# A gated layer on one core: fewer filler matmuls, and a variance pass put ahead of ScalarE's wait for the last probe

## The edit

The filler goes from 26 matmuls to 10. VectorE takes the means of x before it makes the last probe final, instead of after the first three comparisons. ScalarE runs the variance pass of batch 0 before it waits for the last probe, and then all its eight comparisons in a row; before, it ran three comparisons, the variance pass, and the other five.

```diff
-WARM = 26
+WARM = 10
...
-            act.wait_ge(probe_final, 1)
-            for t in SIGNED[0:3]:
-                sign_of(t)
             act.wait_ge(mean_x_set, 1)
             spreads_x(0)
-            for t in SIGNED[3:]:
+            act.wait_ge(probe_final, 1)
+            for t in SIGNED:
                 sign_of(t)
             spreads_x(1)
...
+            dve.wait_ge(base_mm, B)
+            V.tensor_scalar(minus_mean_x[:, :], base_ps[:, :, E], -1.0 / D, None, ALU.mult).then_inc(mean_x_set, 1)
             V.tensor_scalar(in_window[:, :], high[:, :, 1], float(KTH - WINDOW), None, ALU.is_ge)
             dve.drain()
             last_probe = probe[SEARCH % 2]
             V.copy_predicated(last_probe[:, :, 0], in_window[:, :], high[:, :, 0]).then_inc(probe_final, 1)
...
             for t in FLAGGED[0:3]:
                 take_out(t)
-            dve.wait_ge(base_mm, B)
-            V.tensor_scalar(minus_mean_x[:, :], base_ps[:, :, E], -1.0 / D, None, ALU.mult).then_inc(mean_x_set, 1)
```

## The program it belongs to

```python
def _L0_xattn_ref(h, adj_raw, Wq, Wk, gamma_raw):      # h: 4 x 512 x 128
    Q = (h @ Wq.T).reshape(b, n, H, d).transpose(0, 2, 1, 3)
    K = (h @ Wk.T).reshape(b, n, H, d).transpose(0, 2, 1, 3)
    sim = jnp.einsum('bhnd,bhmd->bnm', Q, K) / (jnp.sqrt(jnp.float32(d)) * H)
    k = max(1, int(n * TOP_K_RATIO))                   # 153 of 512
    topk_vals = jax.lax.top_k(sim, k)[0]
    threshold = topk_vals[:, :, -1:]
    sparse_mask = (sim >= threshold).astype(sim.dtype)
    A_learned = jax.nn.sigmoid(sim) * sparse_mask
    A_learned = (A_learned + jnp.swapaxes(A_learned, -1, -2)) * 0.5
    gamma = jax.nn.sigmoid(gamma_raw)
    return (1.0 - gamma) * adj_raw + gamma * A_learned
...
def _L0_ffn_ref(x, gate_w, w1, w2, w3):                # 8 experts, 2 per token, 512 -> 1024 -> 512
    probs = jax.nn.softmax(jnp.einsum('ti,ei->te', xt, gate_w), axis=-1)
    expert_weights, expert_indices = jax.lax.top_k(probs, NUM_ACT)
    expert_weights = expert_weights / expert_weights.sum(axis=-1, keepdims=True)
    x1 = jax.nn.silu(jnp.einsum('ti,eoi->teo', xt, w1))
    x3 = jnp.einsum('ti,eoi->teo', xt, w3)
    expert_outs_all = jnp.einsum('teo,eio->tei', x1 * x3, w2)
...
x = x + jnp.tanh(g_xattn[0]) * _L0_xattn_ref(ctx_512, _layernorm(x, axis=-1), ...)
x = x + jnp.tanh(g_ffn[0]) * _L0_ffn_ref(_layernorm(x, axis=-1), ...)
```

## Baseline

| | |
|---|---|
| time, median of 3 | 782.29 us (782.2 to 782.55) |
| profiled execution | 782.2 us, span 780.4 us |
| TensorE busy | 750.5 us (96%) |
| VectorE / ScalarE / GpSimd busy | 388.1 / 311.4 / 177.9 us |
| mean granted TensorE clock | 0.972 of full speed |
| filler matmuls, L597 | 26 matmuls in 52 records, 82.0 to 88.1 us |
| variance pass L908 | 16 tiles, 65.1 to 85.9 us |

### Its profile

The page is one execution under the profiler, slowest core; times in us unless marked ns, Lnnn a source line. Parts: engine busy times, 40 slices in busy tenths (PEclk is TensorE's granted clock), DMA queues, the critical chain, the costliest instruction groups (busy, mean ns, idle before and its releaser), DMA issues.

```text
span 780.4 us, 10724 instructions
## 1 busy us (share of the span) xinstructions
PE 750.5 (96%) x3451; PEld 584.6 (75%) x3453; DVE 388.1 (50%) x963; ACT 311.4 (40%) x513; POOL 177.9 (23%) x230
## 2 busy tenths in 40 slices
PE   7699998899999999999999999999999999999995
PEld 3594644677888888888888888888888888888884
DVE  3788789863842247223652283224623652283222
ACT  4797575311721246222641181224522631171221
POOL 3204817941112211111111112111111111112111
PEclk9758999999999999999999999999999999999998
DMA  8952356442561227411371155121821461111121
GB/s 314 408 231 109 139 185 231 166 149 82 149 228 27 41 34 280 104 27 27 118 259 27 27 185 194 39 37 31 311 66 27 126 251 27 27 27 32 38 38 28
DMA packets 23103, 94.53 MB, mean 121 GB/s; under 512 B 4336, under 2 KB 4592, under 8 KB 19248
## 3 DMA queue, kind: packets, MB, share of 16 engines
q1 hardware_dynamic: 14496, 70.54, 24.0%
q0 software_dynamic: 8448, 23.81, 14.2%
q10 hardware_dynamic: 144, 0.00, 0.0%
HBM read 74.02 MB, written 20.33 MB: 121 GB/s over the span
## 4 chain that ended last, share of the span: by engine, by line
issue 69%; DVE 10%; POOL 8%; PE 8%; POOLq 3%; DVEq 1%; DMA 1%; ACT 0%; SPq 0%
POOL out L491 5%; DVE front L1045 2%; POOL xtile L452 2%; PE bank L562 1%; PE bank L609 1%; POOLq L488 1%; POOLq L298 1%; PE bank L618 1%; PE bank L535 1%; PE bank L597 1%; DVE scratch L1020 1%; DVE w_lo L1222 1%; PE bank L607 1%; PE bank L525 1%; DMA front<-ctxT 1%
## 5 line engine op out<-in xcount | busy, mean ns | idle before, releaser
L664 PE MATMUL bank<-w_hi,xT_hi 128*128 128x512 f32 x560 | 224.9, 402 | 0.6 <-DVE xT_lo L1390 0.6
L665 PE MATMUL bank<-w_hi,xT_lo 128*128 128x512 f32 x560 | 221.5, 396 | 0.0
L666 PE MATMUL bank<-w_lo,xT_hi 128*128 128x512 f32 x560 | 221.4, 395 | 0.0
L957 ACT ACTIVATE act_g<-bank 128x512 f32<-128x512 f32 x70 | 41.7, 596 | 286.9 <-PE bank L666 286.9
L666 PEld LDWEIGHTS bank<-w_lo,xT_hi 128*128 128x128 f32 x560 | 105.4, 188 | 25.5
L664 PEld LDWEIGHTS bank<-w_hi,xT_hi 128*128 128x128 f32 x560 | 105.6, 189 | 24.9 <-issue 0.8
L665 PEld LDWEIGHTS bank<-w_hi,xT_lo 128*128 128x128 f32 x560 | 105.5, 188 | 23.2
L664 PE MATMUL bank<-w_hi,hT_hi 128*128 128x512 f32 x280 | 116.2, 415 | 1.9 <-DVE hT_lo L1406 1.9
L487 POOL TENSOR_TENSOR y_row<-token_out,no_shift 128x1 int32<-128x1 int32 x35 | 6.4, 184 | 463.6 <-DVE token_out L1412 463.6
L1210 DVE TENSOR_TENSOR w_lo<-raw,w_hi 128x1024 fp32r<-128x1024 f32 x88 | 103.9, 1221 | 14.3 <-ACT w_hi L851 13.3
L666 PE MATMUL bank<-w_lo,hT_hi 128*128 128x512 f32 x280 | 109.8, 392 | 0.0
(11 more groups left out here) (250 smaller groups left out, 742.5 us busy)
## 6 DMA issues: line engine op xcount, KB each, us to landing
raw<-weights SPq DMA_DIRECT2D x24, 2048.0 KB, 7.5
raw<-xT SPq DMA_DIRECT2D x4, 1024.0 KB, 11.5
xb<-x SPq DMA_DIRECT2D x4, 1024.0 KB, 17.5
w_hi<-weights POOLq DMA_DIRECT2D x2, 2048.0 KB, 13.8
found<-xb SPq DMA_DIRECT2D x4, 1024.0 KB, 5.9
out<-xb SPq DMA_DIRECT2D x4, 1024.0 KB, 7.7
found<-scratch SPq DMA_DIRECT2D x1, 2092.0 KB, 31.0
front<-ctxT SPq DMA_DIRECT2D x4, 256.0 KB, 5.0
```

What stands on the lines that cost most here:

```text
L664: nc.tensor.matmul(out_ap, hi, hi_w, start=start, stop=False)
L665: nc.tensor.matmul(out_ap, lo, hi_w, start=False, stop=False)
L666: return nc.tensor.matmul(out_ap, hi, lo_w, start=False, stop=stop)
L957: nc.scalar.activation(act_g[:, s, :], bank[GATE[s]][:, :], ACT.Silu).then_inc(silu_set[s], 1)
```

## Expected

The prediction took TensorE's order of work as the bound where the change acts: 782.3 + 1.1 for the comparison wait + 1.5 for half-clock transposes = 784.9, a little absorbed, so 784.7 us, between 783.1 and 786.8.

## On the chip

The edit cost 0.64% of the run time.

The changed kernel takes 787.12 us in the median of 4 runs (786.49 to 787.72), against 782.25 us (781.21 to 782.55) before: a ratio of 1.0064, with a 95% interval of 1.0047 to 1.0082. It is slower, and by twice what was forecast. The profiled execution took 790.63 us, with a span of 788.6 us; two gathers that landed late in the block loop add about 3 us to that one alone, so the stages ahead of the loop are what to read in it.

The account below looks back on a forecast made before the run.

Parts of the forecast that it names:

- ScalarE's pass over batch 0 is put on the path, and TensorE waits about 1.1 us for the first comparison.: At tile 1: first comparison ends near 66.2 us, TensorE is there at 65.04, and the 1.1 us wait stays.
- GpSimd gets the variance sooner, but nobody on the path waits for it.: At GpSimd after the moved variance pass: the variance comes 2.6 us earlier, with no effect on the path.
- The filler buys nothing by going, since the masked sigmoids come only as it ends.: Before the transposes: filler ends at 88.05 us, masked sigmoids are there at 88.01, so cutting the filler gains nothing.
- The clock falls in the gap, stays low for about 3 us, and costs 1.5 us.: At the transposes: TensorE idles 3.7 us before them, then runs at half clock about 3 us, costing 1.5 us.
- this case: At the transposes: the clock takes two stretches of about 3 us to come back, for 786.5 us in all.
- A little may be absorbed by VectorE's waits in the routing stage.: In the routing stage: VectorE's waits take up a little of the delay, bringing 784.9 us to 784.7.

## Afterwards

### Why the prediction had the direction right and the size wrong

The forecast was 784.7 us, 2.4 over the kernel before, between 783.1 and 786.8. It measured 787.12, 4.9 over (3.8 over on another chip, by the ratio there). **The main cause is the shortened filler: TensorE idles 3.72 us before the transposes, its clock falls to 1.2 GHz for 6.8 us, and the transposes, on the path, lose 2.7 us; with 10 filler matmuls and nothing else changed the kernel was slower by a ratio of 1.0026 (1.0014 to 1.0038), and with the variance pass moved, cutting the filler took it from 784.59 to 786.85 us.** The second cause is the moved variance pass, 1.0017 (1.0005 to 1.0028) by itself. The intervals of the two parts overlap, so that the filler is the greater one rests on the traces, 2.7 us against 1.5 where the transposes begin.

- *ScalarE's pass over batch 0 is put on the path, and TensorE waits about 1.1 us for the first comparison.* Right: it waited 1.03 us in the profile, at 66.01 in place of 65.04. With one comparison put back ahead of the pass, and the filler at 26, the wait was gone and the last gather before the block loop started at 168.30 us, against 168.32 in the kernel before.
- *GpSimd gets the variance sooner, but nobody on the path waits for it.* This step failed, by about 0.5 us. No one waits for the result, yet the scaling of x on GpSimd now starts at 81.69, not 82.36, while the counts come 1 us later, so the two meet, and a pass over 128x8 values on VectorE took 0.60 us for 0.17, and a later one over 128x128 values 0.47 us for 0.33. With the scaling held back until the first sigmoids were masked, they took 0.17 and 0.29 us. The Trainium skill, "SBUF — State Buffer", section "Who interferes with whom", names a port pair that a VectorE tensor_scalar in a 2-port mode and GpSimd hold in turn, each for a whole instruction. The 0.60 us and its return to 0.17 agree with that; that this instruction ran in such a mode no run here shows.
- *The filler buys nothing by going, since the masked sigmoids come only as it ends.* Right: with the short filler alone the transposes still waited for the masking (TensorE idle for 3.64 us, released by VectorE), and with none at all for 6.26 us. That kernel was slower by 1.0022 (1.0011 to 1.0033).
- *The clock falls in the gap, stays low for about 3 us, and costs 1.5 us.* The mechanism was right and the size off: the term was 2.7 us. The low stretch was 6.8 us in both profiles of the full change, and 3.4 us in both with the filler alone cut to 10; between the start of the transposes and the gate's first scores passed 13.2 to 13.3 us with the full change, 12.2 us with the short filler, and 10.5 us before. The forecast had this case, and priced it at 786.5, but its sum took about 3 us of low clock. The five profiles with a cut filler sort by what came first. In both of the full change, and in the one with no filler, the clock fell before the transposes began (at 88.4, 88.0 and 86.5 us, against 89.6, 89.4 and 89.3), so TensorE's idling went on into the low stretch, and the stretch was 6.8 us. In both of the short filler alone the transposes began first (at 87.5 and 89.5, against 87.8 and 90.3), and it was 3.4 us. No run set this order on purpose, so that it decides the length is argued and not shown. The Trainium skill, "TensorE: Matmul & The Clock Gate", section "What's actually happening", says that "the default state is throttled, and activity releases the throttle". The traces agree: with no filler at all the clock was at 0.62 in the window from 86 to 88 us, in which TensorE did nothing.
- *A little may be absorbed by VectorE's waits in the routing stage.* Failed on balance: the lag grew there, from 4.3 us at the gate's first scores to 5.26 us at the last gather before the loop (from 4.0 to 4.78 us in the second profile), and with the move alone from 1.3 to 1.9 us. The traces show where. In the second profile of the full change VectorE waits 0.83 us for a scale of GpSimd's (`lead` for `meta`), where the kernel before has no wait, and the lag goes from 4.0 to 4.7 us across it:

```profile
140.22 0.41 DVE L1249 SCALAR_TENSOR_TENSOR lead<-gap,meta 128x8 f32<-128x8 f32 x2 [0.83 <-POOL meta L439]
```

In the kernel before:

```profile
135.49 0.36 DVE L1251 SCALAR_TENSOR_TENSOR lead<-gap,meta 128x8 f32<-128x8 f32 x2
```

Ahead of it GpSimd's first three comparisons of columns (L446) took 5.40 us for 2.97. Both profiles of the move alone and both of the short filler alone have this wait, of 0.80 to 0.84 us, and these 5.4 us; why GpSimd was slower in them stays open. In the first profile of the full change the three took 3.46 us, there was no such wait, and 0.2 us was absorbed. There another stretch at 1.2 GHz, from 153.2 to 156.6 us, adds to the lag: the twelve expert matmuls that the path goes through take 4.62 us for 3.03. It was not there in the second profile, and a run with the filler at 26 had one like it, from 149.3 to 152.7, so it is not tied to the short filler.

The sum by what was measured: 1.0 waiting, 0.5 beside GpSimd, 2.7 slow transposes, and 0.8 to 1.0 in the routing stage, 5.0 to 5.2 us, against 4.9 measured. The 3.8 us of the other chip are less than that; the terms are from single profiled executions, the times are medians. In the block loop nothing is added: in the second profile of the full change the lag is 4.78 us at its start and 4.64 us at its end.

### What to carry to other kernels

Filler matmuls that end just as the data comes cost nothing here, and cutting them saved nothing; before one cuts them, the question is what clock the next stage on the path would meet, and a part of the filler can be as useless as none. An independent pass fits into an engine's wait only if it is shorter than what is left of the wait: here a pass of 2.8 us was put where 0.3 us of the wait were left. One urgent instruction ahead of it took the lag at the block loop away in the trace, though the times of that kernel, on the chip with the wide spread, could not confirm it. A step that nobody waits for can still cost time by meeting another engine's small instructions on the path.

### What the runs showed of the hardware

- Near 90 and 130 us the clock stayed low for 3.4 or 6.8 us at a time, and which of the two was not the same in every kernel. The stretch near 130 us was 3.4 us in the kernel before, 3.4 and 6.8 us in the two profiles of the full change, 6.8 us in both of the short filler alone, and absent in both of the move alone. So one profile does not size such a term.
- The first low stretch, which begins near 30 us and so ahead of all that the kernels here change, lasted 34.1 us in most profiles and 37.5 us in two, with the short filler and with none. In these two TensorE's first closing with a comparison of ScalarE's came 1.0 to 1.1 us later than in the kernel before, and the transposes at 89.3 and 89.5 in place of 88.1.
- The same kernel spread over 10.6 us on one chip (781.82 to 792.38) and 5.1 us on another. In the four profiles from the former the block loop has single delays of 0.8 to 2.1 us that the profile of the kernel before has not, and its slowest gather landed 7.6 to 8.2 us after its issue; in the profile of the kernel before and in those from the latter the slowest took 4.0 to 4.4 us, the median 3.5 in all. In the changed kernel's first profile the slowest took 7.8 us, and ScalarE waited 5.4 us for one gather, where in the kernel before it waits 1.6 us.
